# Self-attention in a three-layer block: transposed scores without row maxima, and one overflow branch at the end

## The edit

- Scores are made transposed (keys on partitions). 26 rows of zeros and 6 rows with the slopes and positions take the place of the low-by-low part of the 128 contraction rows, so the bias comes out of the same matmul; a second matmul of 128 columns per key tile adds -1e30 above the diagonal.
- No row maxima, no transposes of probabilities: one exponential of 1280 columns per head goes from PSUM to the operand of the value product. Row sums are a product with ones, made per group of four heads beside the value product; VectorE divides.
- Overflow tests are sums made by ScalarE (Copy with accumulation), three per group, in the cross-attention's last block and in the self-attention; the comparisons there go. One branch behind the self-attention replaces that in front of it; the general path now holds both attentions.
- The two blocks become one. GpSimd waits for the normalised x before it makes low weights; the projections of head groups 2 and 3 come behind that of v; within one projection the products with low weights come last. The output projection runs head group by head group.

```diff
@@ test_and_output
-                for g in range(G):
-                    dve.tensor_scalar(low[:, g, :], bank(ps, g), DEN_MIN, None, ALU.is_ge).then_inc(low_done, 1)
-                for g in range(G):
-                    dve.wait_ge(low_done, g + 1)
-                    dve.scalar_tensor_tensor(low[:, g, :], bank(ps, g), DEN_MAX, low[:, g, :], ALU.is_le,
-                                             ALU.mult).then_inc(low_done, 1)
-                dve.tensor_tensor_reduce(out=low[:, :, :], in0=low[:, :, :], in1=mid[:, :, :], scale=1.0, scalar=2.0,
...
                 for i in range(2):
                     act.copy(bh[i][:, :], braw[i][:, :]).then_inc(bias_high, 1)
+                for g in range(G):
+                    sums(act, s, 0, g, junk, bank(ps, g), rden[:, g, :], oacc[:, g, :], junk_free)

+def sums(act, s, layer, g, junk, den, rden, o, junk_free):
+    at = (layer * G + g) * 3
+    for i, (src, scale) in enumerate(((den, 1.0), (rden, 1.0), (o, 0.0))):
+        if 3 * g + i:
+            act.wait_ge(junk_free, 3 * g + i)
+        act.activation(junk[:, :], src, ACT.Copy, scale=scale, accum_out=s.sums[:, at + i:at + i + 1])\
+           .then_inc(junk_free, 1)

@@ self_attention
+            @block.gpsimd
+                for rows, stack in (("alibi_q", qs), ("alibi_k", ks)):
+                    pool.dma_start(stack[0:32, :, :, :], d[rows]).then_inc(alibi_in, 16)
+                for rows, kept in (("causal", causal), ("ident", same)):
+                    pool.dma_start(kept[:, :], d[rows]).then_inc(alibi_in, 16)
+                pool.wait_ge(s.ln.xn_done, 2 * NT)
                 for i in range(3):
                     pool.wait_ge(wh_done, i + 1)
                     pool.tensor_tensor(wl[i][:, :, :], w[i][:, :, :], wh[i][:, :, :].bitcast(F32), ALU.subtract)\
                         .then_inc(wl_done, 1)
...
+                def scores(h):
+                    if h >= 2:
+                        pe.wait_ge(e_done, h - 1)
+                    for c in range(NT):
+                        at = 1536 * (h % 2) + COL[c]
+                        pe.matmul(ps[:, at:at + WIDTH[c]], ks[:, h % HG, h // HG, c * P:c * P + P],
+                                  qs[:, h % HG, h // HG, c * P:T], start=True, stop=False, skip_group_check=True)
+                        last = pe.matmul(ps[:, at:at + P], same[:, :], causal[:, :], start=False, stop=True,
+                                         skip_group_check=True)
+                    last.then_inc(s_made, 1)
...
+                def weighted(g):
+                    pe.wait_ge(e_done, g * HG + HG)
+                    if g:
+                        pe.wait_ge(o_kept, g)
+                        pe.wait_ge(junk_free, 3 * g - 2)
+                    over_keys(g, 7, lambda c, h: s.ones[:, 0:D]).then_inc(den_made, 1)
+                    over_keys(g, 6, lambda c, h: v[:, c, h * D:h * D + D]).then_inc(o_made, 1)
...
+                for h in range(H):
+                    if h + 2 < H:
+                        scores(h + 2)
+                    if h and h % HG == 0:
+                        weighted(h // HG - 1)
+                weighted(G - 1)
+                for g in range(G):
+                    pe.wait_ge(o_kept, g + 1)
+                    for t in range(NT):
+                        last = pe.matmul(bank(ps, t), oT[:, g, t * P:t * P + P], w[3][:, g, :],
+                                         start=(g == 0), stop=(g == G - 1))
...
+            @block.vector
+                def finish(g):
+                    dve.wait_ge(den_made, g + 1)
+                    dve.reciprocal(rden[g % 2][:, :], bank(ps, 7)).then_inc(r_done, 1)
+                    dve.wait_ge(r_done, g + 1)
+                    dve.wait_ge(o_made, g + 1)
+                    dve.tensor_tensor(oT[:, g, :], bank(ps, 6), rden[g % 2][:, :], ALU.mult).then_inc(o_kept, 1)
...
+            @block.scalar
+                def test(g):
+                    act.wait_ge(r_done, g + 1)
+                    act.wait_ge(o_kept, g + 1)
+                    sums(act, s, 1, g, junk, bank(ps, 7), rden[g % 2][:, :], oT[:, g, :], junk_free)
+                for h in range(H):
+                    act.wait_ge(s_made, h + 1)
+                    if h >= 2 * HG:
+                        act.wait_ge(o_made, h // HG - 1)
+                    act.activation(pr[h // HG % 2][:, h % HG, :], ps[:, 1536 * (h % 2):1536 * (h % 2) + TOT], ACT.Exp)\
+                       .then_inc(e_done, 1)
+                    if h % HG == 2 and h > HG:
+                        test(h // HG - 1)
+                test(G - 1)

@@ layer
-            cross_attention(s, d, wide, oacc, x1, bad)
-            is_bad = nc.values_load(bad[0:1, 0:1], min_val=0, max_val=1)
-            with nc.If(is_bad > 0):
+            cross_attention(s, d, wide, oacc, x1)
+        self_attention(s, d, x1, x1, bad)
+        is_bad = nc.values_load(bad[0:1, 0:1], min_val=0, max_val=1)
+        with nc.If(is_bad > 0):
+            with nc.sbuf_tensor("o_acc_g", [P, G, T], F32) as oacc:
                 general_cross(s, d, oacc)
                 cross_output(s, d, oacc, x1)
-        self_attention(s, d, x1, x1)
+            clear_general(s)
+            general_self(s, d, x1, x1)
+            clear_general(s)
```

More of the change, by code:

```diff
@@ L44, with __init__ @@
 class LayerNorm:
-    def __init__(self, s, ctx):
+    def __init__(self, s, ctx, name="ln"):
         nc = s.nc
@@ L104, in wait_kept, with cross_attention @@
         eng.wait_ge(self.act_kept, (before + 1) * NC // 2)
[L107 removed]
+def cross_attention(s, d, wide, oacc, x1):
     nc, ps = s.nc, s.ps
@@ L543, in _, with again, clear_general @@
                     keep_o(NB - 1, G - 1, NB * U)
-        test_and_output(s, d, oacc, dacc, x1, bad)
+        test_and_output(s, d, oacc, dacc, x1)
+def again(s, name):
+    s.general.append(s.nc.alloc_semaphore(name))
+    return s.general[-1]
+def clear_general(s):
+    s.nc.all_engine_barrier()
+    s.nc.clear_and_free_semaphores(s.general)
+    s.general = []
+    s.nc.all_engine_barrier()
 def general_keys_values(s, d, kT_d, v_d, even):
@@ L556, in sem @@
         def sem(name):
-            return ctx.enter_context(nc.semaphore(name))
+            return again(s, name)
         wk, wv = sb("g_wk", [P, NK, C]), sb("g_wv", [P, NK, C])
@@ L798, in test_and_output @@
         bias_in, bias_high, bias_low = sem("bias_in"), sem("bias_high"), sem("bias_low")
-        den_made, rec_done, div_done, o_ready, low_done, mid_done, min_done, sum_made, y_made, out_sum = \
-            [sem(n) for n in ("den_made", "rec_done", "div_done", "o_ready_t", "low_done", "mid_done",
-                              "min_done", "sum_made", "y_made_t", "out_sum_t")]
+        den_made, rec_done, div_done, o_ready, y_made, out_sum, junk_free = \
+            [sem(n) for n in ("den_made", "rec_done", "div_done", "o_ready_t", "y_made_t", "out_sum_t", "junk_free")]
         with nc.Block() as block:
@@ L953, in self_attention @@
         w = s.w
-        strip = sb("strip", [P, T])
+        WIDTH = [T - P * c for c in range(NT)]
+        TOT = sum(WIDTH)
+        COL = (0, 512, 1024, 896)
         qs = sb("q_stack_s", [P, HG, G, T], F32R)
@@ L959, in self_attention @@
         khl = sb("khl_s", [P, 2, G, T], F32R)
+        xn_at = next_place(nc)
+        xn = sb("xn2", [P, NT, C])
+        qf = nc.alloc_sbuf_tensor_at("qf_s", [P, G, T], F32, offset=xn_at)
+        early_at = next_place(nc)
+        xnT = [sb(f"xnT2_{i}", [P, NC, T], F32R) for i in "hl"]
+        wh = [sb(f"w{n}_high", [P, NC, C], F32R) for n in "qkv"]
+        wl = [nc.alloc_sbuf_tensor_at(f"w{n}_low", [P, NC, C], F32R, offset=s.wide_at + 4 * i * NC * C)
+              for i, n in enumerate("qkv")]
@@ new lines, in self_attention @@
+        pr = [nc.alloc_sbuf_tensor_at(f"probs_s{i}", [P, HG, TOT], F32, offset=early_at + 4 * i * HG * TOT)
+              for i in range(2)]
+        oT, rden, junk = sb("oT", [P, G, T]), [sb(f"rden_s{i}", [P, T]) for i in range(2)], sb("junk_s", [P, T])
+        causal, same = sb("causal", [P, P], F32R), sb("same", [P, P], F32R)
+        okm, fine, limit = sb("ok_min", [P, 1]), sb("fine", [P, 6 * G]), sb("limit", [P, 6 * G])
+        (wh_done, wl_done, xh_kept, xl_kept, proj, q_step, k_step, ql_done, kl_done, v_kept, alibi_in, causal_in) = \
+            [sem(n) for n in ("wh_done_s", "wl_done_s", "xh_kept", "xl_kept", "s_proj", "q_step", "k_step_s",
+                              "ql_done_s", "kl_done_s", "v_kept_s", "alibi_in", "causal_in")]
@@ new lines, in self_attention, with stack_q @@
+        q_in = [sem(f"q_in{g}") for g in range(G // 2)]
+        k_in = [sem(f"k_in{g}") for g in range(G // 2)]
+        (s_made, e_done, den_made, o_made, r_done, o_kept, y_made, x_done, junk_free, min_done, fine_done,
+         sum_made) = \
+            [sem(n) for n in ("s_made", "e_done", "den_made_s", "o_made_s", "r_done", "o_kept_s", "y_made_s",
+                              "x_done_s", "junk_free_s", "min_done", "fine_done", "sum_made")]
```

(239 more changed lines are left out.)

20 lines of the change are left out of this document (5 added, 15 removed).

## The program it belongs to

```python
x = x + _L0_xattn_ref(_layernorm(x), ctx_768, ...)
# self-attention of the normalised x: T = 512, H = 16, hd = 32
q, k, v = proj(Wq), proj(Wk), proj(Wv)
scores = einsum('bhqd,bhkd->bhqk', q, k) * hd ** -0.5
scores = scores - slopes[:, None, None] * where(causal, dist, 0.0)   # slopes = (2 ** (-8 / 16)) ** (1..16)
scores = where(causal, scores, -inf)
attn = softmax(scores, axis=-1)
x = x + (einsum('bhqk,bhkd->bhqd', attn, v) -> (T, 512)) @ Wo.T
x = x + _L0_ffn_ref(_layernorm(x), ...)
```

## Baseline

| what | before |
|---|---|
| median of 3 runs | 1278.64 us |
| profiled execution, its span | 1281.39 us, 1279.7 us |
| PE, DVE, ACT, POOL busy over the span | 90%, 81%, 65%, 19% |
| exponential of 1,024 columns from PSUM (L399, cross-attention) | 1027 ns |
| accumulator read behind an exponential of the self-attention (L1249) | 196 ns |
| normalising x for the feed-forward layer (L78, same operation as in the self-attention) | 2.03 us |
| last test instruction of the cross-attention (L877) starts, first work behind the branch (L1075) | 854.37 us, 855.48 us |
| first projection of the self-attention, its last, its first scores (starts) | 872.32, 907.41, 910.80 us |
| last VectorE instruction of the self-attention, first DMA issue of the feed-forward layer (starts) | 1002.98, 1003.44 us |

### Its profile

The page is one execution under the profiler, slowest core; times in us unless marked ns, Lnnn a source line. Parts: engine busy times, 40 slices in busy tenths (PEclk is TensorE's granted clock), DMA queues, the critical chain, the costliest instruction groups (busy, mean ns, idle before and its releaser), DMA issues. The chain is left out here.

```text
span 1279.7 us, 17494 instructions
## 1 busy us (share of the span) xinstructions
PE 1148.6 (90%) x5929; PEld 718.9 (56%) x5929; DVE 1034.8 (81%) x917; ACT 836.3 (65%) x1028; POOL 241.7 (19%) x198
## 2 busy tenths in 40 slices
PE   5699999999999999999999999858777529999998
PEld 4355555555555555555555554226554327878776
DVE  4488988988988889888888888894495447888887
ACT  3277777777777777777777777521474216777766
POOL 2010110110110110110110100143473011343233
PEclk9899999999999999999999999977897659999999
DMA  7843443443444444444444333152810656899982
GB/s 228 198 119 99 99 114 102 99 111 102 98 109 105 98 107 106 98 105 109 97 104 110 95 74 94 38 186 53 179 33 1 229 212 244 333 348 346 351 333 85
DMA packets 73190, 183.92 MB, mean 144 GB/s; under 512 B 13659, under 2 KB 14427, under 8 KB 64430
## 3 DMA queue, kind: packets, MB, share of 16 engines
q1 hardware_dynamic: 69616, 174.59, 46.3%
q0 software_dynamic: 3536, 8.84, 2.5%
HBM read 99.34 MB, written 5.41 MB: 82 GB/s over the span
## 5 line engine op out<-in xcount | busy, mean ns | idle before, releaser
L520 DVE TENSOR_TENSOR den_acc<-den_acc,probs 128x2048 f32<-128x2048 f32 x192 | 455.9, 2375 | 95.7 <-ACT probs L399 89.0
L399 ACT ACTIVATE probs<-psum 128x1024 f32<-128x1024 f32 x384 | 382.2, 1027 | 190.5 <-PE psum L301 179.0
L301 PE MATMUL psum<-wide,k_stack 128*128 128x512 f32 x1024 | 338.2, 413 | 17.1 <-DMA wide<-qh 10.5
L301 PEld LDWEIGHTS psum<-wide,k_stack 128*128 128x128 f32 x1024 | 172.8, 189 | 177.0 <-issue 105.6
L170 POOL TENSOR_TENSOR ctx_l<-ctx_raw,ctx_h 128x512 fp32r<-128x512 f32 x48 | 80.4, 1679 | 629.6 <-ACT ctx_h L403 629.6
L338 PE MATMUL psum<-probs,v 128*32 128x512 f32 x1536 | 191.1, 600 | 0.0
L1319 DVE TENSOR_TENSOR wsplit_l<-w,wsplit_h 128x2048 fp32r<-128x2048 f32 x68 | 154.7, 2286 | 9.2 <-ACT wsplit_h L1315 9.2
L520 DVE TENSOR_TENSOR den_acc<-den_acc,x 128x2048 f32<-128x2048 f32 x64 | 152.9, 2389 | 0.1
L1315 ACT CAST wsplit_h<-w 128x2048 fp32r<-128x2048 f32 x68 | 129.8, 1912 | 16.5 <-PE psum L1636 16.4
L399 ACT ACTIVATE x<-psum 128x1024 f32<-128x1024 f32 x128 | 126.2, 1025 | 0.0
L284 PE MATMUL psum<-wv_h,ctx_h 128*128 128x512 f32 x192 | 76.6, 399 | 12.0 <-DVE wv_l L480 12.0
(11 more groups left out here) (223 smaller groups left out, 1563.7 us busy)
## 6 DMA issues: line engine op xcount, KB each, us to landing
w<-in_w SPq DMA_DIRECT2D x68, 1024.0 KB, 6.7
k_stack<-k_split SPq DMA_DIRECT2D x512, 128.0 KB, 2.7
ctx_raw<-in_ctxT SPq DMA_DIRECT2D x16, 768.0 KB, 4.6
wide<-qh SPq DMA_DIRECT2D x8, 256.0 KB, 6.3
q_stack_s<-qh_s SPq DMA_DIRECT2D x8, 256.0 KB, 5.2
q_stack_s<-ql_s SPq DMA_DIRECT2D x8, 256.0 KB, 5.8
k_stack_s<-khl_s POOLq DMA_DIRECT2D x8, 256.0 KB, 11.4
k_stack_s<-khl_s SPq DMA_DIRECT2D x8, 256.0 KB, 5.2
```

What stands on the lines that cost most here:

```text
L301: last = pe.matmul(sbank(j), ks[:, g, j, c * P:c * P + P], qs[:, j, g, :], start=True, stop=True)
L399: act.activation(pr[i % RING][:, 2 * pair:2 * pair + 2, :], ps[:, pair * 1024:pair * 1024 + 1024], ACT.Exp).then_inc((ea_done, eb_done)[pa ...
L520: dve.tensor_tensor(dacc[:, g, :, :], dacc[:, g, :, :], pr[i % RING][:, :, :], ALU.add).then_inc(den_added, 1)
```

## Timing with the edit

The edit saved 1.6% of the run time.

The kernel takes 1258.71 us, the median of 4 runs (1257.8 to 1260.24), where the kernel before takes 1278.86 us beside it (4 runs, 1277.49 to 1283.21): ratio 0.9837, 95% interval 0.9815 to 0.9858. It is 20.2 us faster; the forecast was 1254 us, with a range of 1244 to 1267.

What follows compares the result with a forecast made beforehand. The prediction took VectorE to bound the old head loop, busy 61.9 of 67 us. Terms in us: loop -20, barrier -3, normalising -4.7, cross-attention sums +4, about -24, giving 1254 us, range 1244 to 1267.

Steps and rivals of the forecast that it cites:

- VectorE's work per head: Head loop: VectorE busy 61.9 of 67 us, nearly all of that work taken away; loop with its end gains about 20 us.
- TensorE's in-order waits, the rival: Old head loop, a follow-up's rival: these waits set the pace; without the scalings the loop stays within 2 us; no chance given.
- a chain per group of four heads: New head loop: row sums 2.7, reciprocal 3.34, division 0.7, three test sums about 0.9 each, next exponential; some 14 us a group.
- the closing stretch: Behind the loop: output projection 14.0 us, closing VectorE work and branch; feed-forward layer starts some 72 us after first scores, before 92.6.
- about 1 us, as before: Between self-attention and feed-forward layer: closing VectorE work and the branch, put at about 1 us.
- The missing barrier: Around the loop: the barrier between the two blocks goes, a gain of 3 us.
- GpSimd's wait: Ahead of the first projection: normalising x without GpSimd beside it falls from 8.47 to 2 us; about 4.7 us gained.
- The test sums in the cross-attention's last block: ScalarE's twelve sums start only behind the bias cast at 847.9 and end near 859, against 855.5: a loss of 4 us.
- The way to the other side: Head loop: TensorE's clock falls in waits, products and output projection about double, time ends near 1283 us; chance of slower 0.04.

## Afterwards

### Why the prediction was right, and which term was mis-sized

**The main cause: VectorE's work per head is gone from the head loop.** From the first scores to the output projection the kernel before takes 76.7 us and the kernel after 57.1: a gain of 19.6 us, where the two profiled spans differ by 22.2 and the medians by 20.2. That this work set the pace is shown in two ways. Over 53 us of the old loop VectorE was busy for 51.9 and stood waiting once, for 0.25 us, so TensorE's in-order waits, the rival, did not hold it up. And a run of the old kernel with only VectorE's scaling of the probabilities left out brought the stretch from 76.7 to 65.8 us.

**What paces the new loop was foreseen.** The prediction described a chain per group of four heads: row sums, reciprocal, division, ScalarE's test sums, next exponential, some 14 us a group and 55 us from the first scores to the last group's products. Measured are 13.6, 16.2 and 10.7 us between the starts of the groups' row sums, and 57.1 us. The run that moved the test sums behind a later exponential, with no work removed, took that stretch to 43.3 us and the kernel to 1245.96 us (ratio to before 0.9711, against 0.9837 for the change). So ScalarE's in-order wait for a division, for the sake of a test that nothing needs yet, gave away 14 us of what the change could have brought: about half as idle time of TensorE, half as the lower clock that TensorE had behind such waits.

**The term that was mis-sized is the closing stretch.** The prediction let the feed-forward layer start 72 us after the first scores, with about 1 us for the branch and little for closing VectorE work. Measured are 78.45 us (982.20 less 903.75), so the loop with its end gained 14.2 us instead of 20. The products took 2 us more than forecast; the rest is two costs behind the output projection. The order of the new projection, head group outermost, makes the last products of all four token tiles in its last quarter, 3.5 of 14.00 us, so VectorE's additions and moments for them, about 1.5 us a tile, run behind TensorE instead of beside it: 17.99 us from the start of the projection to VectorE's last instruction, 15.67 before. That is read from the traces; the other order was not tried. And the branch: ScalarE starts 3.35 us after VectorE's last instruction, where the old barrier without a branch took 0.29. The "about 1 us, as before" of the prediction took a price from the branch at its old place, but the new one jumps over both attentions' general paths. With the general path out of the branch's body ScalarE started 0.26 us behind the flag instead of 3.32. The trace after shows four packets on the instruction queues between 980.4 and 981.6 us, ahead of ScalarE's start at 982.20; the kernel with the short body shows none in its six us there. That agrees with the Trainium skill, "Runtime: NRT & Kernel Launch", section "Instruction fetch mechanics": a taken branch whose target is not in the current window of instruction pages has to fetch it before execution goes on. That ScalarE waited for these packets is not shown: a trace does not tell whose they are. The old branch, over the cross-attention's general path alone, took 0.96 us and has three such packets too, but between 856 and 857 us, behind ScalarE's start at 855.48. How long a body may be before the pause grows was not measured.

**Around the loop the terms held, on the cautious side.** The missing barrier was put at 3 us; the stretch from the first projection to the first scores fell by 4.1, of which 3.0 are TensorE's wait at the barrier and 1.1 its busy time (35.48 to 34.39 us). GpSimd's wait was put at 4.7 us; the first projection starts 6.25 us earlier. The mechanism is shown from both sides: the four normalising instructions took 8.47 us before, 1.92 after, 9.54 in the kernel after without the wait, and 1.92 in the kernel before with it. The Trainium skill, "GPSIMD Engine Reference", section 1 "Specifications", says that GpSimd shares its SBUF interfaces with VectorE and contends with VectorE instructions in a 2-port performance mode or with two SBUF inputs. These rows agree that there is such a contention, for an instruction that reads and writes SBUF; which mode it ran in no run shows. The subtraction from PSUM right behind it took 2.49 us for four beside GpSimd and 2.48 without it. The test sums in the cross-attention's last block were put at a loss of 4 us and cost 1.86: each took 0.74 us instead of 0.9. That the total came as close as it did is in part luck: these terms together came out some 5 us better than forecast, which made up for most of the 6 us by which the loop with its end fell short.

**The way to the other side did not come.** The fear was that TensorE's clock falls in the loop's waits and doubles products and projection. It does fall: a group's row sums took 2.36 us at a granted clock of 1.00, and 4.36 and 4.49 us at 0.51 and 0.50, in pieces behind waits for exponentials. But the mean granted clock of the stretch is 0.82 of full, just as before, and the output projection took 14.00 us in both kernels, at a granted clock of 1.00.

### What to carry to other kernels

When a loop's bottleneck engine is relieved, look at every in-order queue for an instruction that nothing in the loop needs but that waits for something late; here, moving such tests was worth 13.8 us of the loop, 70% of what the change itself gained in it. Price a branch by the code that it jumps over and by what stands right behind it, not by the same branch elsewhere. Keep GpSimd off SBUF while VectorE has a short SBUF-to-SBUF step on the critical path: one wait gave 6 to 7.5 us of its stage in either kernel.

### What was not expected

A wait moves a contention rather than ending it. With GpSimd's work put later, a VectorE cast from SBUF to SBUF, 0.43 us otherwise, takes 3.70 us beside it, in the kernel after:

```profile
874.74 3.70 DVE L1147 CAST qh_s<-qf_s 128x512 fp32r<-128x512 f32 x1
```

```profile
873.55 4.60 POOL L1032 TENSOR_TENSOR wv_low<-wv_s,wv_high 128x2048 fp32r<-128x2048 f32 x1
```

In the old kernel with only the wait put in, the same cast takes 2.94 us. In both it ends 0.3 us behind GpSimd's instruction. It costs nothing in the kernel after, because TensorE works without a gap through the projections.

The clock made one difference come out smaller than the stage that caused it. The kernel after without GpSimd's wait began its scores 7.5 us later, relative to the start of the self-attention, but then needed only 53.77 us to the output projection, at a mean clock of 0.90 instead of 0.82 with the same instructions. Why the low stretches were shorter there was not tried.
